# First loads from two queues with a wait at each use, and other row splits for the first and last tile

**Profile.** The page is one execution under the profiler, slowest core; times in us unless marked ns, Lnnn a source line. Parts: engine busy times, 40 slices in busy tenths (PEclk is TensorE's granted clock), DMA queues, the critical chain, the costliest instruction groups (busy, mean ns, idle before and its releaser), DMA issues.

```text
span 614.3 us, 13782 instructions
## 1 busy us (share of the span) xinstructions
PE 485.2 (79%) x4664; PEld 396.6 (65%) x4664; DVE 369.4 (60%) x1467; ACT 356.3 (58%) x1147; POOL 177.3 (29%) x285
## 2 busy tenths in 40 slices
PE   0834677789769779778987976759899997999992
PEld 0522465566656667566665755648788996999992
DVE  1356788859967967995995897876047341112110
ACT  0358889687768787968777877865314320111110
POOL 4040432502422330360252233442023531222221
PEclk9967689659668777975966977769999997999997
DMA  8010170100010010039900000130459451693223
GB/s 277 16 44 1 43 267 19 43 3 10 1 46 10 2 45 3 11 89 305 291 7 3 12 0 2 56 115 2 147 185 372 110 142 32 177 293 52 35 37 85
DMA packets 38249, 52.03 MB, mean 85 GB/s; under 512 B 3953, under 2 KB 31857, under 8 KB 38161
## 3 DMA queue, kind: packets, MB, share of 16 engines
q1 hardware_dynamic: 21584, 23.15, 13.2%
q10 hardware_dynamic: 11808, 18.88, 9.2%
q0 software_dynamic: 4784, 9.12, 6.4%
HBM read 35.40 MB, written 16.79 MB: 85 GB/s over the span
## 4 chain that ended last, share of the span: by engine, by line
PE 42%; DVE 21%; ACT 17%; POOL 10%; issue 6%; DMA 1%; SPq 1%; POOLq 0%; ACTq 0%; DVEq 0%
ACT junk L668 12%; PE bank L1160 7%; PE bank L1170 7%; DVE junk L798 5%; PE bank L495 4%; PE bank L467 4%; PE bank L1312 4%; PE bank L1323 3%; POOL e L934 2%; POOL guess L909 2%; PE bank L564 2%; DVE st_scores L785 2%; PE bank L480 2%; PE bank L514 2%; POOL lists L1282 2%
## 5 line engine op out<-in xcount | busy, mean ns | idle before, releaser
L668 ACT ACTIVATE junk<-scores,u_it 128x256 bf16<-128x256 f32 x440 | 217.0, 500 | 19.6 <-POOL u_it L913 11.4
L798 DVE SCALAR_TENSOR_TENSOR junk<-scores,u_it,blank 128x256 bf16<-128x256 f32 x200 | 86.5, 480 | 3.1 <-POOL u_it L913 3.1
L668 ACT ACTIVATION_READ_ACCUMULATOR junk<-scores,u_it 128x1 f32 x440 | 84.9, 193 | 0.0
L1176 ACT ACTIVATE scores<-bank 128x512 f32<-128x512 f32 x24 | 14.3, 597 | 80.0 <-PE bank L1160 80.0
L434 PE MATMUL bank<-wv,ctxT 128*128 128x256 f32 x128 | 46.1, 538 | 8.9 <-ACT scores L605 8.9
L785 DVE BATCH_NORM_STATS2 st_scores<-scores 128x6 f32<-128x256 f32 x128 | 43.3, 411 | 10.2 <-ACT scores L605 9.4
L434 PEld LDWEIGHTS bank<-wv,ctxT 128*128 128x128 f32 x128 | 35.3, 283 | 21.5 <-ACT scores L605 14.0
L375 POOL TENSOR_SCALAR ve<-mv 128x1 f32<-128x1 f32 x24 | 5.7, 237 | 143.8 <-DVE mv L369 143.6
L392 PE MATMUL bank<-ident,xn 128*128 128x128 f32 x74 | 17.0, 328 | 35.8 <-DVE xn L381 31.5
L605 ACT ACTIVATE scores<-bank 128x512 f32<-128x512 f32 x64 | 34.1, 606 | 13.0 <-PE bank L448 12.9
L448 PE MATMUL bank<-kT,q_bd 32*128 32x256 f32 x256 | 33.8, 474 | 9.5 <-ACT kT L600 8.3
(11 more groups left out here) (190 smaller groups left out, 1071.1 us busy)
## 6 DMA issues: line engine op xcount, KB each, us to landing
lists<-blank SPq DMA_DIRECT2D x1, 9540.0 KB, 37.6
ctxT<-in_ctxT SPq DMA_DIRECT2D x8, 512.0 KB, 4.1
wup<-in_upT ACTq DMA_DIRECT2D x4, 1024.0 KB, 5.2
wdn<-in_downT ACTq DMA_DIRECT2D x4, 1024.0 KB, 8.7
wup<-in_upT POOLq DMA_DIRECT2D x2, 1024.0 KB, 8.2
wdn<-in_downT POOLq DMA_DIRECT2D x2, 1024.0 KB, 11.0
scores<-in_upT ACTq DMA_DIRECT2D x2, 1024.0 KB, 5.6
scores<-in_downT ACTq DMA_DIRECT2D x2, 1024.0 KB, 9.1
```

Of the source, the lines that this page charges most:

```text
L668: last = act.activation(junk[:, b, j, :], s_sb[i][:, b, j, :], ACT.Relu, bias=u_it[:, it, b, j:j + 1], accum_out=f_it[:, it, b, j:j + 1])
L798: last = dve.scalar_tensor_tensor(out=junk[:, b, j, :], in0=s_sb[i][:, b, j, :], scalar=u_it[:, it, b, j:j + 1], in1=zeros, op0=ALU.add, o ...
```

**Timings so far.**

- time, median of 3 runs (lowest to highest): 613.79 us (613.65 to 615.39)
- the profiled execution's own time, its span: 616.49 us, 614.3 us
- granted TensorE clock, mean share of full speed: 0.839
- busy: PE / DVE / ACT / POOL: 485.2 / 369.4 / 356.3 / 177.3 us
- chain that ended last: PE / DVE / ACT / POOL: 42% / 21% / 17% / 10% of the span

**Computes.**

```python
def sparsemax(x):                       # over 256 keys
    x = x - jnp.max(x, axis=-1, keepdims=True)
    zs = -jnp.sort(-x, axis=-1)
    ...
    return jnp.clip(x - tau, 0.0)       # tau so that a row sums to 1

def xattn(q, k, v, ...):                # 16 heads of 16, D = 256
    ...
    scores = jnp.einsum('bhqd,bhkd->bhqk', qh, kh) * scale
    attn = sparsemax(scores)
    ...
x = x + xattn(layernorm(x), ctx, ctx, ...)        # x 16x64x256, ctx 16x256x256
x = x + window_attention(layernorm(x), ...)       # window of 7
x = x + mixture_of_experts(layernorm(x), ...)     # 8 experts, 2 for each token
```

**Patch.** The first loads are issued by ScalarE (identity, wq, biases, parity, bo, pick) and SyncE (wk, wv, bv), with a semaphore for each use, and an engine waits for a load at tile 0 where it first reads it. GpSimd sets five of its seven first tiles to their values only after the first norm's factor. For tile 0 VectorE sums 8 rows and ScalarE 8, for tile 7 VectorE 7 and ScalarE 9; for the six others it stays 5 and 11, with ScalarE's groups cut 3, 4, 4 instead of 4, 4, 3. The first evaluation waits for the start values of those batches that its group reads, group by group.

```diff
-DVE_ROWS = [(0, 2), (2, 4), (4, 5)]
-ACT_ROWS = [(5, 9), (9, 13), (13, 16)]
+ROWS = {0: 8, T - 1: 7}
+COMMON = 5
+def thirds(a, b):
+    n = b - a
+    ends = [a, a + (n + 2) // 3, a + (n + 2) // 3 + (n + 1) // 3, b]
+    return list(zip(ends, ends[1:]))
+def dve_rows(t):
+    return thirds(0, ROWS.get(t, COMMON))
+def act_rows(t):
+    return [(5, 8), (8, 12), (12, 16)] if ROWS.get(t, COMMON) == 5 else thirds(ROWS[t], BT * NJ)
...
-        loads_q = [(wq, w_d("wq")), (bqk, a["bqk"]), (parity, a["parity"]), (ident, a["ident"]), (pick, a["pick"]), (bor, a["bo"])]
-        loads_kv = [(wk, w_d("wk")), (wv, w_d("wv")), (bvr, a["bv"])]
+        loads_act = [(ident, a["ident"], "w_ident"), (wq, w_d("wq"), "w_q"), (bqk, a["bqk"], "w_bq"), (parity, a["parity"], "w_bq"),
+                     (bor, a["bo"], "w_bo"), (pick, a["pick"], "w_pick")]
+        loads_sp = [(wk, w_d("wk"), "w_k"), (wv, w_d("wv"), "w_v"), (bvr, a["bv"], "w_bv")]
...
             if step == "norm":
+                if t == 0:
+                    pe.wait_ge(sem("w_ident"), 16)
                 pe.wait_ge(*due("xn1", t))
...
         def act_evals(act, it, half, t, i):
-            if half == 0 and it == 0:
-                act.wait_ge(*due("start_step", t, PER["start_step"]))
-                if after_first(t):
+            if it == 0:
+                act.wait_ge(*due("start_step", t, STARTS * (((act_rows(t)[half][1] - 1) // NJ) + 1)))
+                if half == 0 and after_first(t):
                     act.wait_ge(*due("sum_act", t, 0))
+                    if ROWS.get(t, COMMON) != ROWS.get(t - 1, COMMON):
+                        act.wait_ge(*due("sum_dve", t, 0))
             elif half == 0:
                 act.wait_ge(*due("update_step", t, level(it - 1, READY[it - 1] - 1)))
-            for m in range(*ACT_ROWS[half]):
+            for m in range(*act_rows(t)[half]):
...
             if step == "stats":
                 ln_rstd(pool, 0, t)
+                if t == 0:
+                    for dst in (vz[0], vz[1], vz2, u_out):
+                        pool.memset(whole(dst), 0.0).then_inc(sem("zeroed"), 1)
+                    pool.memset(ones[:, :], 1.0).then_inc(sem("zeroed"), 1)
...
         def _(sp):
             sp_front(sp, 0, 0)
-            for dst, src in loads_q:
-                sp.dma_start(whole(dst), src).then_inc(sem("w_q"), 16)
-            for dst, src in loads_kv:
-                sp.dma_start(whole(dst), src).then_inc(sem("w_kv"), 16)
+            for dst, src, name in loads_sp:
+                sp.dma_start(whole(dst), src).then_inc(sem(name), 16)
             sp_front(sp, 0, 1)
...
         def _(act):
-            weights_arrived(act)
+            for dst, src, name in loads_act:
+                act.dma_start(whole(dst), src).then_inc(sem(name), 16)
             passes(act, "ACT", act_step)
...
         def _(dve):
             dve.memset(zeros, 0.0).then_inc(sem("zeros"), 1)
-            weights_arrived(dve)
             dve.wait_ge(sem("zeros"), 1)
-            dve.wait_ge(sem("zeroed"), ZEROED)
             passes(dve, "DVE", dve_step)
```

More of the change, by code:

```diff
@@ L152 @@
        "sum_act": 3 * EVALS, "sum_dve": 3 * EVALS, "off_step": 3}
-ZEROED = 7
+ZEROED = 5
 PARTS = [(0, 5), (5, T - 1), (T - 1, T)]
@@ L411, in pe_front @@
             if step == "queries":
+                if t == 0:
+                    pe.wait_ge(sem("w_q"), 16)
                 pe.wait_ge(*read_out("xnT", t))
@@ L419, in pe_front @@
             if step == "keys":
+                if t == 0:
+                    pe.wait_ge(sem("w_k"), 16)
                 pe.wait_ge(sem(f"ctx_in{i}"), n * 16 + 16)
@@ L429, in pe_front @@
                 b = int(step[-1])
+                if t == 0:
+                    pe.wait_ge(sem("w_v"), 16)
+                    pe.wait_ge(sem(f"ctx_in{i}"), 16)
                 wait_free(pe, step, t)
@@ L475, in pe_back @@
                 b = int(step[-1])
+                if t == 0 and b == 0:
+                    pe.wait_ge(sem("w_pick"), 16)
                 if b == 0:
@@ L595, in act_front @@
             if step == "keys":
+                if t == 0:
+                    act.wait_ge(sem("w_bq"), 32)
                 for c in range(KC):
@@ L695, in dve_front @@
             if step == "queries":
+                if t == 0:
+                    dve.wait_ge(sem("w_bq"), 32)
                 dve.wait_ge(*full("q", t))
@@ L701, in dve_front @@
                 b = int(step[-1])
+                if t == 0:
+                    dve.wait_ge(sem("zeroed"), ZEROED)
+                    dve.wait_ge(sem("w_bv"), 16)
                 dve.wait_ge(*full(step, t))
@@ L788, in dve_evals @@
         def dve_evals(dve, it, half, t, i):
-            if half == 0 and it == 0:
-                dve.wait_ge(*due("start_step", t, PER["start_step"]))
-                if after_first(t):
+            if it == 0:
+                dve.wait_ge(*due("start_step", t, STARTS * (((dve_rows(t)[half][1] - 1) // NJ) + 1)))
+                if half == 0 and after_first(t):
                     dve.wait_ge(*due("sum_dve", t, 0))
+                    if ROWS.get(t, COMMON) != ROWS.get(t - 1, COMMON):
+                        dve.wait_ge(*due("sum_act", t, 0))
             elif half == 0:
                 dve.wait_ge(*due("update_step", t, level(it - 1, READY[it - 1] - 1)))
-            for m in range(*DVE_ROWS[half]):
+            for m in range(*dve_rows(t)[half]):
                 b, j = divmod(m, NJ)
@@ L920, in pool_front @@
             if step == "xb":
+                if t == 0:
+                    pool.wait_ge(sem("w_bo"), 16)
                 pool.wait_ge(sem(f"x_in{i}"), n * 16 + 16)
@@ L1372, in pool_blocks @@
             expert_loop(pool, pool_block)
-        def weights_arrived(eng):
-            eng.wait_ge(sem("w_q"), 16 * len(loads_q))
-            eng.wait_ge(sem("w_kv"), 16 * len(loads_kv))
         @block.sync
@@ L1407, in _ @@
         def _(pe):
-            weights_arrived(pe)
             passes(pe, "PE", pe_step)
@@ L1436, in _ @@
         def _(pool):
[L1437 to L1440, removed]
+            for dst, value in ((nhalf, -0.5), (phalf, 0.5)):
+                pool.memset(whole(dst), value).then_inc(sem("halves"), 1)
+            pool.wait_ge(sem("halves"), 2)
             passes(pool, "POOL", pool_step, before_back=pool_first_experts)
```

**Outcome.** The kernel now needs 0.65% less time.

The changed kernel took 611.24 us (median of 7 runs, 609.79 to 612.02), beside 615.33 us for the kernel before in the same comparison (7 runs, 613.65 to 616.1). The ratio is 0.9935, with a 95% interval of 0.9916 to 0.9953: faster by about 4 us, where 9.4 were forecast. The profiled execution took 611.5 us with a span of 609.7 us (616.49 and 614.3 before), and its mean granted TensorE clock was 0.849.

A forecast was written before the change was run, and what follows sets the result against it. It took the start to be bound by all engines waiting for nine weight loads, and tile 0's evaluations by ScalarE. Sum: 613.8 - 6.5 (loads) - 3.7 (tile 0) + 0.8 (drain) = 604.4 us, range 600.5 to 609.0.

The forecast's parts named there:

- The loads: Kernel start: first statistics wait only for their input, landing at about 3 us, not for all nine loads; 7 us earlier.
- The serial chain behind it keeps its lengths: Start, behind the first input: statistics, transpose, queries and keys keep their durations, passing on a gain of 6.5 us.
- The forecast's other assumption: Start: the other weights should be in when the serial chain reaches them; no separate size given.
- Tile 0's rows: Tile 0's five evaluations: three rows fewer on ScalarE gain 4.5 us in the first four, the fifth costs 0.8; net 3.7.
- Tile 7's rows: Drain: VectorE takes seven rows instead of five, two before the placement, losing 0.8 us; ScalarE's gain there stays hidden.
- The middle tiles: Six middle tiles: ScalarE keeps 11 rows, regrouped 3, 4, 4; put at zero.
- The forecast's rival: Six middle tiles: longer later group delays each of five evaluations by one row, 14.9 us, about 619 us; slower overall 0.03.

**Why the prediction was wrong: a fill moved beside the first normalization.**

The main cause first. The change moved GpSimd's fills of five tiles from the idle start to just behind its part of the first norm, where VectorE's normalization runs. Beside the fills the normalization took 4.82 us; with the fills held back until it was done, and nothing else altered, it took 0.41 us, and the kernel took 606.35 us instead of 611.24. So some 4.2 us (by spans) to 4.9 us (by medians) were lost there, of the 5.3 us that lie between the forecast gain of 9.4 us and the measured one of 4.1.

- **The loads.** The forecast was that the first statistics would wait for their input alone and start 7 us earlier. They did: at 3.10 us instead of 10.06, with the input landing 2.26 us after its issue. This step was right.
- **The serial chain behind it keeps its lengths.** This is the step that failed: statistics, transpose, queries and keys were to pass the gain on, 6.5 us of it. The chain was taken over row by row from the kernel before, but the diff also moved work of GpSimd, which was off the chain, to a time where it met the chain. The normalization grew by 4.0 us (0.83 to 4.82). Against it, 1.4 us that the forecast did not have: ScalarE's table load of 1.28 us had stood in the chain, and now ran while ScalarE waited. At the first copy of ScalarE the lead was 4.48 us (15.53 to 11.05). Then 0.5 us were given back, and the first evaluation on ScalarE started 3.93 us earlier (37.39 to 33.46), not 6.5. The 0.5 us belong to the rows, not to the loads: from GpSimd's first step on tile 0's start values to ScalarE's first sum 7.9 us passed in the two traces with 5 rows on VectorE, and 8.4 in three of the four with 8, where VectorE's first sums now stand beside the second half of the start values. The forecast's other assumption, that the weights are in when the chain reaches them, held only behind the slow normalization: with the fills held back the queries waited 0.70 us for wq. A warning stood in the trace before: tile 0's normalization took 0.82 us beside an addition on GpSimd, and tile 1's 0.41 us alone, at 79.19 us. The Trainium skill (SBUF — State Buffer, Who interferes with whom) says that a VectorE `tensor_scalar` in a two-port mode and a GpSimd instruction exclude each other, and that the one that issues second blocks until the first finishes. The trace agrees on the order and the outcome: the first fill began at 4.94 us, the normalization at 5.01, and its end at 9.81 lies 0.44 us behind the end of the three large fills at 9.37, about its own 0.41. That the normalization ran in a two-port mode no trace shows.
- **Tile 0's rows.** The forecast was that three rows moved from ScalarE to VectorE would gain 3.7 us: 4.5 in the first four of five evaluations, less 0.8 in the fifth. From ScalarE's first sum to the moment when VectorE copies tile 0's threshold 39.48 and 39.45 us passed in the two traces with 5 rows on VectorE, and 37.65 to 37.68 in the four with 8: the split is worth 1.8 us. The mechanism was right and the size off. ScalarE's rows left the path, but VectorE's work took their place. By the updates that close them, the five evaluations gained 1.5, -0.9, 1.5, 0.7 and -1.1 us: the first and the third what three rows cost ScalarE, while in the second VectorE became the chain (it waits for tile 1's queries, 39.94 to 41.31 us, and then sums eight rows). So the first four gave 2.7 us of the 4.5, and the fifth cost 1.1 instead of 0.8.
- **Tile 7's rows.** The forecast was that two more rows on VectorE cost 0.8 us before the step that starts GpSimd's scatter of lists, the placement, and nothing behind it. From tile 6's threshold to the placement 9.10 us passed with seven rows on VectorE and 8.3 to 8.5 with five, so that part was right. But the loss grows behind it: to tile 6's second normalization 26.6 us against 25.4 to 25.8, and to tile 7's threshold 46.5 to 46.7 us against 44.4 to 45.4. So the loss is 1 to 2 us at tile 7's threshold, and it eats what tile 0's split gains: with the new loads and fills but the rows as before the kernel took 609.85 us, no more than with the whole change. What is left of it at the end is not settled. With tile 7 alone put back to five rows the kernel took 608.98 us (ratio 0.9886, 0.9851 to 0.9922, which overlaps the changed kernel's interval), but in its trace 0.84 us of the lead were there at the start, and behind tile 7's threshold 1.7 us of it were lost again, 1.15 of them in a stretch where the granted TensorE clock was 0.85 instead of 1.00.
- **The middle tiles.** The regrouping of ScalarE's rows from 4, 4, 3 to 3, 4, 4 was put at zero, and it is zero within the scatter: from tile 0's threshold to tile 6's 302.8 to 303.6 us passed with the groups 3, 4, 4 and 302.3 to 303.4 with 4, 4, 3. The forecast's rival, one row's time lost in each evaluation of these six tiles (14.9 us, a time of about 619 us), fell.

The sum of the measured parts, at tile 7's threshold: 3.9 us from the start, 1.8 from tile 0, about 0.3 between, less 1.3 in the drain, is 4.7 us; there the lead was 4.78, and at the end of the span 4.6. With the fills held back until the normalization was done the gain was 9.4 us by medians (615.79 to 606.35), the very number of the forecast, but that is luck: ScalarE's first sum came 8.4 us earlier instead of 6.5, tile 0's split gave 1.8 us instead of 3.7, and the drain cost 1.3 up to tile 7's threshold instead of 0.8. Not settled is why the kernel with the new loads and fills but the old rows came out 5.7 us ahead in the span when its first sum was only 4.05 us ahead, and why the runs with the new rows alone spread from 608.82 to 617.18 us.

**What to carry to other kernels.**

When a diff moves idle-time work of another engine, look at what the work will now stand beside, and not only at whether it is on the chain; the duration of a step is taken over only if its neighbours are. Where one trace holds the same operation with two durations (here 0.82 and 0.41 us), find out what ran beside the slow one before adding it up. A row taken from the engine on the path is worth its full time only until the other engine, with all that stands in its order, becomes the path.

**What the runs showed of the hardware.**

- A 128x256 normalization on VectorE that takes 0.41 us alone took 4.80 us beside three GpSimd fills (1.79, 1.79 and 0.94 us). It ended 0.44 us after the last of the three, about its time alone, as if it had waited for the whole run of them, though each was an instruction of its own. Two small fills of 0.19 us each (9.33 to 9.66) stand beside its end and did not add to it. The trace shows its start and end only, not what it did between.
- The other direction, smaller: when VectorE's sums, which read two tiles, began at 29.76 us beside GpSimd's start values, two of GpSimd's operations took 0.47 and 1.90 us instead of 0.20 and 1.66. Two more traces with the new row split have the same (0.47 or 0.48, and 1.89 or 1.90 us); it was not tested by itself.

```profile
26.05 1.66 POOL L951 TENSOR_TENSOR guess<-guess,phalf 128x8 f32<-128x8 f32 x1
...
29.76 0.45 DVE L840 SCALAR_TENSOR_TENSOR junk<-scores,u_it,blank 128x256 bf16<-128x256 f32 x1
29.80 0.47 POOL L950 TENSOR_SCALAR guess<-guess 128x8 f32<-128x8 f32 x1
...
30.23 1.90 POOL L951 TENSOR_TENSOR guess<-guess,phalf 128x8 f32<-128x8 f32 x1
```

- With the first loads issued by two engines most landed later after their issue: wq, 256 KB, 3.9 us with one queue, 4.5 in the changed kernel and up to 5.7 in the others with two queues; wk, 256 KB, 3.6 and 5.7. The identity, 64 KB and now first in its queue, landed sooner, 2.4 us instead of 3.1. The order of the loads changed too, so the number of queues is not shown to be the cause.
